# Layer 1 of a four-layer model: three of five experts by taking out the two lowest, and mixed heads padded to three full pieces

## What was changed

Instead of three rounds that each take the highest of what is left, there are two rounds that each take the lowest. The mask is then one minus both picks. Ties go to the higher index, by weights 1 to 5 in place of 5 to 1. The first round reads the scores themselves, so the copy is gone, and L1_PICKS, the steps of one group, goes from 22 to 14. The buffer of the mixed heads grows from 320 to 384 columns and moves to an unused part of another region; its last 64 columns are cleared once by GpSimd, and the projection's weights are padded with 64 rows of zeros by the host, and loaded by one transfer in place of two. All three transposes and the three matmuls of the projection then have 128 rows, and ScalarE moves the transposed piece out in one instruction.

```diff
--- before.py
+++ after.py
@@ -1194,8 +1194,11 @@
 L1_ROW = L1_H * L1_DH
 L1_KINDS = ("q", "k", "v")
 L1_UNITS = 2 * 3 * L1_E
-L1_PICKS = 22
-L1_PIECES = ((0, P), (1, P), (2, L1_E * L1_DH - 2 * P))
+L1_PICKS = 14
+L1_DROPS = L1_E - L1_K
+L1_CLEARED = 7
+L1_PIECES = -(-L1_E * L1_DH // P)
+L1_SPARE = (4384, 4384 + 2 * L1_PIECES * P)
 
 
 def heads(ap):
@@ -1229,7 +1232,8 @@
         self.prod, self.acc_qk, self.acc_v = work.ring(3), work.ring(4), work.ring(4)
         self.turned = [[[work.take(GW) for _ in range(2)] for _ in range(2)] for _ in range(2)]
         self.p, self.pt, self.o = work.ring(2), work.ring(2), work.ring(2)
-        self.kept, self.heads_mixed, self.at = work.ring(2), work.ring(2, L1_E * L1_DH), work.ring(2, 3 * P)
+        self.kept, self.at = work.ring(2), work.ring(2, L1_PIECES * P)
+        self.heads_mixed = Arena(k.regions[0], L1_SPARE[1], L1_SPARE[0]).ring(2, L1_PIECES * P)
         self.fo, self.mixed = work.take(GW), work.ring(2)
         self.xr, self.u, self.h = work.take(GW), work.ring(2), work.ring(2)
         self.mx, self.rs = work.ring(4, 8), work.ring(2, 2 * L1_H)
@@ -1243,7 +1247,7 @@
                   "l1_comb_out", "l1_fo", "l1_silu", "l1_gated")
         self.misc_free = self.turn_free = None
 
-    SMALL, BIG = 16 * 7, 16 * 6
+    SMALL, BIG = 16 * 7, 16 * 5
 
     def load(self, sp, on):
         s, ins = self.k.sem, self.k.ins
@@ -1254,8 +1258,7 @@
         sp.dma_start(self.Wsd, ins["L1_Wsd"][:, :]).then_inc(s["l1_big"], 16)
         for w, name in zip(self.Wx, ("L1_Wq", "L1_Wk", "L1_Wv")):
             sp.dma_start(w, ins[name][:, :].rearrange("p (e n) -> p e n", e=L1_E)).then_inc(s["l1_big"], 16)
-        sp.dma_start(self.Wo[:, 0:2, :], ins["L1_Wo"][0:2 * P, :].rearrange("(c p) n -> p c n", p=P)).then_inc(s["l1_big"], 16)
-        sp.dma_start(self.Wo[0:64, 2, :], ins["L1_Wo"][2 * P:, :]).then_inc(s["l1_big"], 16)
+        sp.dma_start(self.Wo, ins["L1_Wo"][:, :].rearrange("(c p) n -> p c n", p=P)).then_inc(s["l1_big"], 16)
 
 
 
@@ -1395,19 +1398,16 @@
         s, done, at = self.k.sem, self.k.sem["l1_picks"], L1_PICKS * g
         five = lambda ap: ap.rearrange("p (n w) -> p n w", w=L1_E)
         row = self.col.unsqueeze(2).to_broadcast([P, self.NR, L1_E])
-        weight = self.k.order[:, EXPERTS - L1_E:EXPERTS].unsqueeze(1).to_broadcast([P, self.NR, L1_E])
+        weight = self.k.count[:, 1:L1_E + 1].unsqueeze(1).to_broadcast([P, self.NR, L1_E])
         score, mask = self.score[g % 3], self.mask[g % 3]
         on.wait_ge(s["l1_scored"], g + 1)
-        on.wait_ge(done, at)
-        v.tensor_copy(self.left, score).then_inc(done, 1)
-        at += 1
-        yield
-        for r in range(L1_K):
+        for r in range(L1_DROPS):
+            left = score if r == 0 else self.left
             on.wait_ge(done, at)
-            v.tensor_reduce(self.col, five(self.left), AX.X, ALU.max).then_inc(done, 1)
+            v.tensor_reduce(self.col, five(left), AX.X, ALU.min).then_inc(done, 1)
             yield
             on.wait_ge(done, at + 1)
-            v.tensor_tensor(five(self.tmp), five(self.left), row, ALU.is_equal).then_inc(done, 1)
+            v.tensor_tensor(five(self.tmp), five(left), row, ALU.is_equal).then_inc(done, 1)
             yield
             on.wait_ge(done, at + 2)
             v.tensor_tensor(five(self.tmp), five(self.tmp), weight, ALU.mult).then_inc(done, 1)
@@ -1420,18 +1420,16 @@
             yield
             on.wait_ge(done, at + 5)
             if r == 0:
+                v.scalar_tensor_tensor(out=self.left, in0=self.pick, scalar=4.0, in1=score,
+                                       op0=ALU.mult, op1=ALU.add).then_inc(done, 1)
+                yield
                 on.wait_ge(s["residual"], GROUPS * self.n + g - 2)
-                v.tensor_copy(mask, self.pick).then_inc(done, 1)
-            else:
-                v.tensor_tensor(mask, mask, self.pick, ALU.add).then_inc(done, 1)
-            yield
-            at += 6
-            if r < L1_K - 1:
-                v.scalar_tensor_tensor(out=self.left, in0=self.pick, scalar=-4.0, in1=self.left,
-                                       op0=ALU.mult, op1=ALU.add).then_inc(done, 1)
-                at += 1
+                v.tensor_scalar(mask, self.pick, -1.0, 1.0, ALU.mult, ALU.add).then_inc(done, 1)
                 yield
-        on.wait_ge(done, at)
+                at += 7
+        v.tensor_tensor(mask, mask, self.pick, ALU.subtract).then_inc(done, 1)
+        yield
+        on.wait_ge(done, at + 6)
         v.tensor_tensor(score, score, mask, ALU.mult).then_inc(done, 1)
         yield
 
@@ -1631,24 +1629,25 @@
     def tensor_turn_mixed(self, pe, on, m):
         s = self.k.sem
         on.wait_ge(s["l1_over"], 5 * (m + 1))
-        self.wait_misc(on, s["l1_at"], 2 * m + 2)
-        for c, w in L1_PIECES:
-            last = pe.transpose(self.b_misc[0:w, c * P:(c + 1) * P], self.heads_mixed[m % 2][:, c * P:c * P + w], self.k.ident)
+        on.wait_ge(s["l1_decay"], L1_CLEARED)
+        self.wait_misc(on, s["l1_at"], m + 1)
+        for c in range(L1_PIECES):
+            last = pe.transpose(self.b_misc[:, c * P:(c + 1) * P], self.heads_mixed[m % 2][:, c * P:(c + 1) * P], self.k.ident)
         last.then_inc(s["l1_comb_turn"], 1)
 
     def scalar_turned_mixed(self, a, on, m):
         s = self.k.sem
         on.wait_ge(s["l1_comb_turn"], m + 1)
         on.wait_ge(s["l1_comb_out"], m - 1)
-        a.activation(self.at[m % 2][:, 0:2 * P], self.b_misc[:, 0:2 * P], ACT.Copy).then_inc(s["l1_at"], 1)
-        a.activation(self.at[m % 2][0:64, 2 * P:3 * P], self.b_misc[0:64, 2 * P:3 * P], ACT.Copy).then_inc(s["l1_at"], 1)
+        a.activation(self.at[m % 2], self.b_misc[:, 0:L1_PIECES * P], ACT.Copy).then_inc(s["l1_at"], 1)
 
     def tensor_project_out(self, pe, on, m):
         s = self.k.sem
-        on.wait_ge(s["l1_at"], 2 * m + 2)
+        on.wait_ge(s["l1_at"], m + 1)
         self.wait_misc(on, s["l1_fo"], m + 1)
-        for c, w in L1_PIECES:
-            last = mm(pe, self.b_misc[:, 0:P], self.Wo[0:w, c, :], self.at[m % 2][0:w, c * P:(c + 1) * P], first=c == 0, last=c == 2)
+        for c in range(L1_PIECES):
+            last = mm(pe, self.b_misc[:, 0:P], self.Wo[:, c, :], self.at[m % 2][:, c * P:(c + 1) * P], first=c == 0,
+                      last=c == L1_PIECES - 1)
         last.then_inc(s["l1_comb_out"], 1)
 
     def scalar_projected(self, a, on, m):
@@ -1723,10 +1722,10 @@
         self.vector_merge(v, on)
         for _ in range(5):
             yield
-        on.wait_ge(s["l1_decay"], 3)
+        on.wait_ge(s["l1_decay"], L1_CLEARED - 2)
         for c in range(2):
             v.tensor_scalar(self.decay[:, c, :], self.one, self.a_log[:, c:c + 1], None, ALU.mult).then_inc(s["l1_decay"], 1)
-        on.wait_ge(s["l1_decay"], 5)
+        on.wait_ge(s["l1_decay"], L1_CLEARED)
         for n, _ in enumerate(self.vector_route(v, on, 0)):
             if n % 4 == 3:
                 yield
@@ -1813,6 +1812,8 @@
         on.wait_ge(s["residual"], GROUPS * self.n)
         gp.memset(self.one, 1.0).then_inc(s["l1_decay"], 1)
         gp.memset(self.h[0], 0.0).then_inc(s["l1_decay"], 1)
+        for m in range(2):
+            gp.memset(self.heads_mixed[m][:, L1_E * L1_DH:], 0.0).then_inc(s["l1_decay"], 1)
         for slot in range(self.SLOTS):
             if 0 <= slot - 2 < L1_UNITS * BATCH:
                 self.gpsimd_add(gp, on, slot - 2)
@@ -1835,7 +1836,7 @@
             "L1_Cw": T("L1_attn_c_w"), "L1_Dw": a["L1_attn_d_w"], "L1_Ow": T("L1_attn_out_w"), "L1_cols": cols16,
             "L1_Wsd": np.concatenate([a["L1_ffn_Ws"], a["L1_ffn_Wd"]], axis=1),
             "L1_Wq": by_one(a["L1_ffn_Wq"]), "L1_Wk": by_one(kv[:, 0]), "L1_Wv": by_one(kv[:, 1]),
-            "L1_Wo": a["L1_ffn_Wo"].reshape(DH, E, P).transpose(1, 0, 2).reshape(E * DH, P)}
+            "L1_Wo": np.pad(a["L1_ffn_Wo"].reshape(DH, E, P).transpose(1, 0, 2).reshape(E * DH, P), ((0, L1_PIECES * P - E * DH), (0, 0)))}
```

## What the kernel has to compute

```python
H, E, DH, K = (8, 5, 64, 3)
ss = sigmoid(x @ Ws).reshape(b, t, H, E)
sd = sigmoid(x @ Wd).reshape(b, t, H, E)
ms = _topk_mask(ss, K)          # ones at the three highest of five
md = _topk_mask(sd, K)
ss_g, sd_g = ss * ms, sd * md
q = einsum('bthed,bthe->bhtd', q5, sd_g)
k = einsum('bthed,bthe->bhtd', k5, ss_g)
v = einsum('bthed,bthe->bhtd', v5, ss_g)
attn = softmax(einsum('bhid,bhjd->bhij', q * scale, k))
out = einsum('bhij,bhjd->bihd', attn, v)
o5 = einsum('bthd,dm->bthm', out, Wo).reshape(b, t, H, E, DIM)
return einsum('bthem,bthe->btm', o5, md)
```

## The kernel as it stood

| what | value |
|---|---|
| time, median of 3 | 2921.56 us |
| span of the profiled execution | 2983.9 us |
| TensorE matmul busy | 2684.1 us, 90% |
| VectorE busy | 1941.2 us, 65% |
| ScalarE busy | 1320.6 us, 44% |
| GpSimd busy | 1239.8 us, 42% |

### Its profile

The page is one execution under the profiler, slowest core; times in us unless marked ns, Lnnn a source line. Parts: engine busy times, 40 slices in busy tenths (PEclk is TensorE's granted clock), DMA queues, the critical chain, the costliest instruction groups (busy, mean ns, idle before and its releaser), DMA issues.

```text
span 2983.9 us, 40531 instructions
## 1 busy us (share of the span) xinstructions
PE 2684.1 (90%) x14378; PEld 1731.9 (58%) x14378; DVE 1941.2 (65%) x3806; ACT 1320.6 (44%) x3421; POOL 1239.8 (42%) x1116
## 2 busy tenths in 40 slices
PE   6899699999999999978879999999987988988888
PEld 3465245555555555544446666665546877766766
DVE  5778576877877777647657777776665272646633
ACT  4454424334344344344446666664542223355442
POOL 2553067677677677734542333320001340333331
PEclk8899799999999999989999999999977776889898
DMA  4453200000000000028012222211002211212113
GB/s 164 137 181 113 98 1 1 1 1 1 1 1 1 1 1 1 1 92 214 31 49 56 65 69 67 69 52 41 8 32 94 68 57 43 60 29 65 33 47 92
DMA packets 172520, 159.55 MB, mean 53 GB/s; under 512 B 98736, under 2 KB 149168, under 8 KB 171504
## 3 DMA queue, kind: packets, MB, share of 16 engines
q1 hardware_dynamic: 149536, 90.92, 10.9%
q0 software_dynamic: 22784, 66.05, 7.2%
HBM read 127.16 MB, written 59.51 MB: 63 GB/s over the span
## 4 chain that ended last, share of the span: by engine, by line
PE 42%; DVE 7%; ACT 3%; issue 2%; another core or an unknown queue 1%; DMA 0%; POOL 0%; SPq 0%; POOLq 0%; DVEq 0%; ACTq 0%
PE bank L65 37%; PE bank L2053 4%; DVE work L2009 1%; DVE work L3289 1%; ACT L3231 1%; DVE work L3071 0%; ACT weights_odd L2937 0%; DVE work L3337 0%; DVE work L1986 0%; DVE weights_odd L3339 0%; DVE weights_odd L3337 0%; DVE work L3488 0%; PE bank L2884 0%; DVE weights_even L3289 0%
## 5 line engine op out<-in xcount | busy, mean ns | idle before, releaser
L1492 POOL TENSOR_TENSOR work<-work 128x512 f32<-128x512 f32 x384 | 494.8, 1289 | 305.6 <-DVE work L1484 285.4
L65 PE MATMUL bank<-work 64*128 64x256 f32 (+5 forms) x4384 | 588.2, 351 | 23.4 <-DVE work L3488 7.2
L65 PE MATMUL bank<-weights_odd,normed_channels 128*128 128x512 f32 (+3 forms) x1152 | 520.4, 561 | 52.7 <-DVE work L1484 52.0
L65 PEld LDWEIGHTS bank<-work 64*128 64x128 f32 (+4 forms) x4384 | 412.4, 171 | 225.1 <-issue 144.7
L1484 DVE TENSOR_TENSOR work<-bank,work 128x512 f32<-128x512 f32 x360 | 244.4, 685 | 104.2 <-PE bank L65 100.3
L2023 ACT ACTIVATE work<-bank,work 128x256 f32<-128x256 f32 x512 | 236.0, 472 | 156.3 <-DVE work L2009 145.9
L65 PEld LDWEIGHTS bank<-weights_odd,normed_channels 128*128 128x128 f32 x1152 | 187.4, 198 | 183.2 <-DVE work L1484 94.2
L2009 DVE TENSOR_REDUCE work<-bank 128x2 f32<-128x512 f32 x256 | 165.3, 685 | 172.3 <-PE bank L65 151.5
L595 POOL DMA_INDIRECT weights_even<-in_L_Wx,expert_slots x112 | 111.6, 996 | 355.6 <-PE bank L668 270.9
L1559 ACT ACTIVATE work<-bank,work 128x256 f32<-128x256 f32 x256 | 119.0, 470 | 290.1 <-DVE work L1546 289.9
L65 PE MATMUL bank<-work,weights_odd 128*128 128x512 f32 (+3 forms) x520 | 209.3, 518 | 34.3 <-ACT work L3253 9.0
(11 more groups left out here) (343 smaller groups left out, 4633.6 us busy)
## 6 DMA issues: line engine op xcount, KB each, us to landing
filter_matrices<-in_L_filters SPq DMA_DIRECT2D x24, 512.0 KB, 8.1
work<-filter_matrices SPq DMA_DIRECT2D x16, 768.0 KB
weights_even<-noted_rows SPq DMA_DIRECT2D x56, 132.0 KB
noted_rows<-in_empty SPq DMA_DIRECT2D x11, 660.0 KB, 10.3
noted_rows_in<-in_empty SPq DMA_DIRECT2D x8, 660.0 KB, 10.2
weights_odd<-noted_rows_in SPq DMA_DIRECT2D x40, 132.0 KB
work<-token_rows SPq DMA_DIRECT2D x16, 256.0 KB, 3.0
token_rows_out<-in_zeros SPq DMA_DIRECT2D x6, 640.0 KB, 20.1
```

What stands on the lines that cost most here:

```text
L65: return pe.matmul(out, lhsT, rhs, start=first, stop=last, skip_group_check=True)
L1492: gp.tensor_tensor(self.sum_of(p), self.sum_of(p), self.product_of(p), ALU.add).then_inc(s["l1_add"], 1)
```

## Expected

TensorE was taken as layer 1's first limit, VectorE, which evicts every expert product, as the second. First group 5 us plus other seven 12 us gave 17 us: 2921.6 - 17 = 2904.6, predicted 2905 us, between 2889 and 2918 us.

## On the chip

Run time stayed within half a per cent, down by 0.38%.

The changed kernel took 2914.24 us, the median of 20 runs (2910.28 to 2923.09); the kernel before, over 20 runs, 2926.16 us. The ratio is 0.9962, with a 95% interval of 0.9952 to 0.9972: 11 us less by the ratio, 12 by the medians, between 8 and 14 us. The time lies inside the range given and 9 us above the 2905 us forecast: about half of that is the kernel before, which took 2926.16 us here and 2921.56 us in the three runs ahead of the forecast, and the other half that the gain is two thirds of the 17 us forecast.

What follows compares the result with a forecast made beforehand.

Steps and rivals of the forecast that it cites:

- The first group's choice comes back nearly whole: Layer 1, behind the norm and ahead of all products, with TensorE waiting: 5 us of VectorE work come back nearly whole.
- The other seven groups give back a third: Layer 1, choice spread one step to a slot: a third of 5.3 us a group returns, 12 us in seven groups.
- TensorE's idle time of 40 us from 470 to 1170 us caps the gain: Layer 1, 470 to 1170 us: TensorE stays nearly full, and its 40 us of idle time cap the gain.
- The padding counts for nothing: Layer 1's transposes and projection: count and columns stay, 64 rows become 128, ScalarE's two evictions become one; counted as nothing.
- The strongest way to the other side: Layer 1: fuller TensorE lowers its clock from 0.99 to 0.96 over 700 us, losing 21 us, 2926 us; slower: 0.04.

## Afterwards

### Why the prediction was right in its range and wrong in a step

The kernel became 12 us faster (8 to 14). The main cause that the runs show is worth 4 us of it: eight VectorE steps fewer stand ahead of the first product, and TensorE waits for them. From the last residual of layer 0 to the first eviction of a product it took 39.9 us before and 36.2 after; over all eight kernels traced, 39.9 to 40.9 us with three rounds in the first group, and 35.8 to 36.6 with two. One more microsecond came in group 0, whose pipeline is still filling, and none in groups 2 to 5.

The rest of the gain is not shown to have one cause. In the two traces layer 1 took 996.1 us before and 988.4 after, 7.7 less. Beyond those 5 us, the padded projection gave 1.2 in group 0, and the other differences go with pieces in which the granted clock was half, which differ between the two executions: before had a piece of 3.4 us in group 1, which cost 1.6, and two in group 6 (118.9 us against 116.9 with one), and the changed kernel took 2.3 us more behind group 6, with 35 us at half the clock there against 22. The 4 us by which the timed gain exceeds the 7.7 were not placed; one execution of each kernel was traced, and the timed intervals are 6 us wide.

- *The first group's choice comes back nearly whole, 5 us.* Nearly right: 4.2 us in the mean of all kernels, because nothing else runs on VectorE between the norm's last step and the first product. It is less than the 5.3 worked out, since the steps take 0.33 to 0.49 us there, with GpSimd quiet, and not the 0.47 to 0.99 of the means, which were taken where GpSimd is busy 499 of 700 us.
- *The other seven groups give back a third, 12 us.* Wrong, the step that failed. Groups 2 to 5 took 116.1 us each before and 116.1 in the mean after. The third was taken from averages over 700 us: VectorE 534 us busy, TensorE's waits for it 51.7 us. By slot (a group has 60, with one expert product each) there are two places. In slots 36 to 43 VectorE is busy 17.4 of 17.9 us and sets the pace; in slots 44 to 55 TensorE is busy 24.8 of 25.2. The choice starts in slot 30, one step to a slot, so with 14 steps it ends in slot 43. What the change removed stood in slots 44 to 51, in TensorE's shadow, and brought 0.8 us; the 14 steps that stayed are those that hurt. Slots 36 to 43 even came 1.1 us dearer (19.0 against 17.9 us); 0.7 of it is VectorE's busy time, as three steps there met GpSimd and before two (last section). A group that meets no half clock did fall from 116.1 to 115.2 us, but the padding alone is worth 1.2 us, so the two rounds cost it 0.3. With the same 14 steps begun in slot 44 the kernel took 2893.81 us, 0.9901 of before; with no choice in groups 1 to 7 it took 2900.04 us, 0.9914. The waits of TensorE were real, and the work taken out wasn't what they waited for. The Trainium skill, "Perfetto Trace Analysis", section "Optimization Strategies", advises to work on the engines that block the matmul engine where it idles; this trace agrees, if engine is read as instruction and slot: less work on VectorE in general gave 0 us in groups 2 to 5, moving it gave 3.7 in a group that meets no half clock.
- *TensorE's idle time of 40 us from 470 to 1170 us caps the gain.* It held as a number, and isn't a bound. With the choice begun in slot 44 a group that meets no half clock is 4.6 us shorter than before, 111.5 against 116.1, where TensorE was idle 6.9 us; that is about 28 us in the 700. But only 2.6 of the 4.6 came out of the idle time: TensorE's busy time fell too, from 109.2 to 107.2 us, without an instruction fewer. So span less busy does not say what can be won.
- *The padding counts for nothing.* Mis-sized: 1.2 us in a group that meets no half clock. It isn't the one eviction of 0.49 us in place of 0.38 + 0.26, as the gap of TensorE's weight loads ahead of the projection is the same in both kernels. It is the third of the projection's three matmuls, of 64 rows between others of 128: its weight load started 0.31 us after the one ahead, and so did the next of 128 rows, where 0.11 is usual. With 128 rows throughout all are 0.11 apart, 0.39 us less a projection, and the products gain it at three of the four in a group. With the padding alone such a group would take 114.9 us, an estimate (116.06 less the 1.12 that the piece at half the clock costs there). It was invisible in the time, 0.9996 of before, as groups 2 to 5 each met such a piece, and those of before none.
- *The strongest way to the other side: a fuller TensorE lowers its clock.* The mechanism showed, at a smaller price: not 0.96 over the 700 us but single pieces of 3.4 us. Of groups 2 to 5, none had one before, two after, all four with the padding alone, three with the choice begun in slot 44. A piece costs 1.1 to 1.7 us by where it falls. The 0.97 of the stretch from 1117 to 1170 us, from which the 0.96 was taken, was one such piece, at 1125.8 us, and no lower clock over the whole.

So the forecast fell into its range with one term, the 5, nearly right at 4, and the other, the 12, near 1. That the measured gain still is 12 us is luck as far as the forecast goes: the rest of it comes from terms that weren't counted or isn't placed.

### What to carry to other kernels

A share of idle or busy time over a long stretch doesn't say what a removed instruction is worth. Cut the period into slots, find those in which the engine that is to be relieved is itself at 95%, and see whether the work that goes is work that stood there; a shorter run of steps begun in the same slot frees its end, not its start. And before an engine's work is cut, try to move it: one number in a schedule was worth more here than eight instructions of 22. A small matmul of 64 rows between ones of 128 has a price, 0.39 us here, that its mean hardly shows (0.32 us against 0.28); it stands in the distance between the weight loads.

### What the runs showed that was not expected

**A VectorE step with two inputs from SBUF can cost more than twice as much beside GpSimd.** In the order of time of the changed kernel, group 3, VectorE and GpSimd:

```profile
753.74 2.68 POOL L1490 TENSOR_TENSOR work<-work 128x512 f32<-128x512 f32 x2
...
755.45 1.32 DVE L1410 TENSOR_TENSOR work<-work 128x320 f32<-128x320 f32 x1
...
756.38 1.38 POOL L1619 TENSOR_TENSOR work<-work,weights_odd 128x512 f32<-128x512 f32 x1
756.70 0.68 DVE L1482 TENSOR_TENSOR work<-bank,work 128x512 f32<-128x512 f32 x1
```

L1410 takes 0.49 us with GpSimd quiet, as at the head. Here it begins while GpSimd is in its second addition, which ends at 756.4 us, and itself ends 0.35 us after that; GpSimd's next one, begun meanwhile, then takes 1.38 us. The eviction L1482, whose one input is a bank, stays at 0.68 us beside GpSimd. In slots 36 to 43 three of the steps left were caught so (1.32, 1.38 and 1.18 us), and two of the steps of before. The Trainium skill, "SBUF — State Buffer", section "Who interferes with whom", says that a VectorE instruction with two SBUF inputs and a GpSimd instruction that reads SBUF exclude each other for a whole instruction. These rows agree in the main: L1410 ends 0.35 us behind the addition, a little less than its 0.49 alone.

**Half the clock in single pieces of 3.4 us, in step with the groups.** In the changed kernel they stand at 580, 812 and 1044 us, every second group, in slots 6 to 9, and at no other time between 450 and 1100 us; with the padding alone at 584.5 us in such a place, and then at 772, 888, 1004 and 1120 us, every group from 3 to 6, beside slots 43 to 46. Before, they stand at 470, 1054 and 1126 us, in groups 1 and 6. The granted clock falls to 1.2 GHz there, with 2.4 GHz ahead of it and behind it. Ahead of the pieces in slots 6 to 9 the evictions show a gap of 4.67 us between the products of slots 4 and 5, in which TensorE is partly idle, but groups that go free have the same gap. What decides in which group it happens stays open: the group of 115.2 us that goes free has the same instructions as the one of 116.9 that doesn't. No run was made on it.
